# A mixture-of-experts router: one scan over a whole block for the rank among equal logits

### What does this kernel compute?

```python
x = x + 0.5 * ffn(layernorm(x));  x = x + attn(layernorm(x));  x = x + 0.5 * ffn(layernorm(x))

def ffn(x):                                   # x: tokens x 256
    logits = x @ gate_w.T                     # tokens x 16
    topk_w, topk_idx = top_k(softmax(logits), 4)
    topk_w = topk_w / sum(topk_w)             # scores: topk_w at topk_idx, else 0
    act = silu(x @ w1[e]) * (x @ w3[e])       # for each expert e
    return sum_e scores[:, e] * (act @ w2[e])
```

### What does the change do?

The eight scans of a block, each over the 16 experts of one tile and begun from that tile's number of logits above, become one scan over all 128 elements of a partition, whose running sum is multiplied by a zero at the first expert of each tile. This scan starts from 0 and stands in `compare`; `choose` adds the number above in one instruction over the block. The tile `resets` holds the zeros and ones.

```diff
--- before.py
+++ after.py
@@ -265,6 +265,7 @@
         score = sb("score", [P, BT, E], F32)
 
         ones = sb("ones", [P, E * BT], F32)
+        resets = sb("resets", [P, BT, E], F32)
         steps_of_128 = sb("steps_of_128", [P, BT], F32)
         slot_numbers = sb("slot_numbers", [P, SLOT_TILES], F32)
         counts = sb("counts", [P, E, BT], F32)
@@ -670,6 +671,8 @@
         def _(dve):
             steps = Steps(dve, steps_sem)
             dve.memset(ones[:, :], 1.0)
+            steps.then(dve.memset(resets[:, :, :], 1.0))
+            dve.memset(resets[:, :, 0:1], 0.0)
             dve.memset(counted[:, 0:1, 0:1], 0.0)
             dve.memset(tile_ends[:, 0:1], 0.0)
             for i in range(BT):
@@ -727,13 +730,13 @@
                 least = top8[:, :, TOP_K - 1:TOP_K].broadcast_to([P, BT, E])
                 dve.tensor_tensor(above[:, :, :], logit[:, :, :], least, ALU.is_gt)
                 steps.then(dve.tensor_tensor(equal[:, :, :], logit[:, :, :], least, ALU.is_equal))
+                dve.tensor_tensor_scan(place[:, :, :].rearrange("p i e -> p (i e)"), resets[:, :, :].rearrange("p i e -> p (i e)"),
+                                       equal[:, :, :].rearrange("p i e -> p (i e)"), 0.0, ALU.mult, ALU.add)
                 steps.then(dve.tensor_reduce(n_above[:, :], above[:, :, :], AX.X, ALU.add))
 
             def choose(b):
-                for i in range(BT):
-                    ins = dve.tensor_tensor_scan(place[:, i, :], ones[:, 0:E], equal[:, i, :], n_above[:, i:i + 1],
-                                                 ALU.mult, ALU.add)
-                steps.then(ins)
+                steps.then(dve.tensor_tensor(place[:, :, :], place[:, :, :],
+                                             n_above[:, :].rearrange("p (i a) -> p i a", a=1).broadcast_to([P, BT, E]), ALU.add))
                 steps.then(dve.scalar_tensor_tensor(equal[:, :, :], place[:, :, :], float(TOP_K), equal[:, :, :],
                                                     ALU.is_le, ALU.mult))
                 if b >= 2:
```

### What did one profiled run look like?

How to read it: one execution, slowest core, us unless ns; L and a number is a source line. 1 busy time by engine, 2 the same in 40 slices (tenths; PEclk the granted TensorE clock), 3 DMA queues, 4 the chain that set the end, 5 groups by cost and what they waited for, 6 DMA issues and landing times. The chain is left out here.

```text
span 1547.0 us, 30284 instructions
## 1 busy us (share of the span) xinstructions
PE 1405.2 (91%) x9668; PEld 952.0 (62%) x9668; DVE 1038.6 (67%) x2828; ACT 776.2 (50%) x1317; POOL 640.8 (41%) x679
## 2 busy tenths in 40 slices
PE   4899999999978768999999999999698999999997
PEld 3777888988856622333333333333377888898886
DVE  5765636366788668888888788786167564444667
ACT  4413566555135523676566566567461245655530
POOL 3371342777644460223222232223235407077665
PEclk9999999999989967999999999999789999999999
DMA  7741566888326920353334343300131227588873
GB/s 255 246 190 59 178 201 192 263 256 247 105 59 172 226 89 1 47 72 50 43 43 65 41 63 43 42 3 2 46 105 62 95 77 247 156 259 253 252 232 109
DMA packets 159212, 198.95 MB, mean 129 GB/s; under 512 B 18180, under 2 KB 132440, under 8 KB 159064
## 3 DMA queue, kind: packets, MB, share of 16 engines
q1 hardware_dynamic: 140632, 146.67, 36.4%
q0 software_dynamic: 18432, 50.36, 10.3%
HBM read 105.21 MB, written 91.49 MB: 127 GB/s over the span
## 5 line engine op out<-in xcount | busy, mean ns | idle before, releaser
L1626 ACT ACTIVATE attn_prob<-attn_b_ps 128x1024 f32<-128x1024 f32 (+3 forms) x352 | 304.1, 870 | 204.6 <-PE attn_b_ps L1832 203.4
L505 POOL DMA_INDIRECT xs_dram<-ffn_xn,ffn_index x192 | 190.2, 990 | 253.1 <-DVE ffn_index L780 196.8
L1812 PE MATMUL attn_a_ps<-k_rows,q_rows 96*128 96x512 bf16 (+3 forms) x768 | 246.5, 349 | 23.9 <-DVEq L1664 7.3
L1677 DVE CUSTOM_DVE_ANT_0 attn_scored<-attn_a_ps,mask_wide 128x384 bf16<-128x384 f32 (+2 forms) x384 | 202.7, 556 | 43.3 <-PE attn_a_ps L1812 37.6
L519 POOL DMA_INDIRECT ffn_gathered<-ys_dram,ffn_index x192 | 195.4, 1018 | 82.5 <-issue 56.0
L1566 POOL TENSOR_SCALAR_AFFINE_SELECT attn_prob<-attn_prob 128x512 f32<-128x512 f32 x128 | 81.2, 636 | 348.6 <-ACT attn_prob L1626 346.3
L824 DVE TENSOR_TENSOR ffn_xs_lo<-ffn_xt_ps,ffn_xs_hi 128x512 fp32r<-128x512 f32 x144 | 97.7, 679 | 154.8 <-ACT ffn_xs_hi L596 154.2
L1682 DVE TENSOR_REDUCE attn_max_a<-attn_a_ps 128x1 f32<-128x512 f32 (+1 forms) x272 | 180.8, 688 | 28.8 <-PE attn_a_ps L1812 24.5
L1832 PE MATMUL attn_b_ps<-q_rows,k_rows 98*128 98x512 bf16 (+3 forms) x768 | 187.8, 333 | 0.3 <-ACT attn_prob L1626 0.3
L1856 PE MATMUL attn_o_ps<-attn_prob,attn_v_now 128*17 128x256 f32 (+1 forms) x2560 | 188.0, 367 | 0.0
L1812 PEld LDWEIGHTS attn_a_ps<-k_rows,q_rows 96*128 96x128 bf16 x768 | 69.5, 98 | 190.1 <-DVE attn_max_a L1682 70.2
(11 more groups left out here) (209 smaller groups left out, 2619.7 us busy)
## 6 DMA issues: line engine op xcount, KB each, us to landing
ffn_xs<-xs_dram SPq DMA_DIRECT2D x138, 256.0 KB, 3.5
ys_dram<-ffn_y SPq DMA_DIRECT2D x138, 256.0 KB, 2.8
xs_dram<-ffn_y SPq DMA_DIRECT2D x16, 768.0 KB, 10.9
qk_parts<-proj_cut SPq DMA_DIRECT2D x32, 384.0 KB, 3.1
k_rows<-qk_parts SPq DMA_DIRECT2D x96, 128.0 KB, 4.9
q_rows<-qk_parts SPq DMA_DIRECT2D x96, 128.0 KB, 7.4
ffn_w_stage<-in_L_ffn_w_dram SPq DMA_DIRECT2D x64, 128.0 KB, 2.4
x_res<-in_L_attn_x_dram SPq DMA_DIRECT2D x4, 1024.0 KB, 8.3
```

Of the source, the lines that this page charges most:

```text
L505: pool.indirect_dma_start(xs_dram[(b + 1) % 2], bass.IndirectOffsetOnAxis(index[:, b, i, k:k + 1], 0), xn[:, b % 2, i, :], None, bounds_ch ...
L1626: act.activation(prob[PROB[kt]][:, h:h + heads, prob_at(kt, kt * P):prob_at(kt, S)], b_ps[:, slot, :].rearrange("p (h t) -> p h t", h=head ...
L1677: ins = dve.tensor_tensor_reduce(out=scored[:, bank, part], in0=a_ps[:, bank, part], in1=mask_wide[:, HALF - keys:HALF], scale=1.0, scalar ...
L1812: ins = pe.matmul(a_ps[:, bank, i * keys:end], q_rows[q][0:SROWS, h0 + i, qt * P:(qt + 1) * P], k_rows[q][0:SROWS, h0 + i, first:first + k ...
```

### How fast was the old version?

| | before |
|---|---|
| time, median of 3 runs | 1553.34 us (1551.98 to 1553.5) |
| span of the profiled execution | 1547.0 us |
| TensorE matmul busy | 1405.2 us (91%) |
| VectorE busy | 1038.6 us (67%), 2828 instructions |
| ScalarE busy | 776.2 us (50%) |
| GpSimd busy | 640.8 us (41%) |

### What was predicted before the run?

TensorE was taken to bound the stages where the change acts. Block 1's 0.75 us in each of two FFNs (1.5 us) plus the slot stage's small gain summed to 1.5 to 2.3 us: 1551.6 us expected, between 1547.5 and 1555.5.

### What happened to the run time?

New time over old: 0.9962, so close to no change.

| | before | after |
|---|---|---|
| time, median of 20 runs each | 1552.11 us (1545.14 to 1555.36) | 1544.3 us (1539.53 to 1551.04) |
| span of the profiled execution | 1547.0 us | 1543.9 us |
| VectorE busy | 1038.6 us, 2828 instructions | 1030.4 us, 2784 instructions |
| TensorE matmul busy | 1405.2 us | 1403.4 us |

The ratio is 0.9962, with an interval of 0.9949 to 0.9976: 5.9 us less, between 3.7 and 7.9; the two medians of the table lie 7.8 us apart. Single executions spread over some 10 us, so the two profiled spans, which differ by 3.1 us, are one draw of each. What the change did is read from the places where it acts.

What follows compares the result with a forecast made beforehand.

Steps and rivals of the forecast that it cites:

- at most 0.2 us for each of the four routings: Slot stage: TensorE starts its next matmul without idle time, 0.2 us after the cut, so each routing gains at most that.
- `choose` gets about 0.95 us shorter in the slot stage: Slot stage, VectorE: eight scans of 1.26 us leave `choose`, one addition of 0.29 us stays; about 0.95 us shorter.
- the addition would share the stall against GpSimd in block 1: Block 1's `choose`: about 1.9 of the scans' 2.96 us look like a stall on GpSimd's subtraction, which the addition would share.
- TensorE's wait for the mask fall by 0.75 us: Block 1, each FFN: addition ends near 1163.0 instead of 1163.77 us, about 0.75 us off the path; 1.5 us for both.
- an addition that does not stall: Block 1's `choose`: if the addition did not stall, each block 1 would give over 2 us; time near 1548.
- The way to the other side: `compare`, both FFNs: scan meets a GpSimd subtraction, waits over 2 us, delays the gate; near 1556 (slower by over 0.2%: 0.11).

### Why was the prediction wrong?

The kernel became 5.9 us faster (3.7 to 7.9; 1552.11 to 1544.3 us) where 1.5 to 2.3 us had been forecast, with 1551.6 us as the likeliest time and a range down to 1547.5 us.

**The main cause of the gain is the slot stage**, which the prediction had counted as almost nothing. With the one scan in the slot stage alone the kernel took 0.9942 of the time before (0.9921 to 0.9962); with the one scan in the dense stage alone 1.0003 (0.9977 to 1.0029). The slot pair whose products follow `choose` (from its first product to the first of the next pair) takes 3.1 to 3.6 us instead of 4.0 to 4.1, four times: 3.4 us in sum. The two halves are not told apart as sharply as the ratios look, because the executions with the dense stage alone had a lower mean granted clock (0.9565) than those of the kernel before (0.9579) and with the slot stage alone (0.9586). An estimate from the 63 executions of the kernel before, of either stage alone and of the one scan kept in `choose`, with the same straight line in the granted clock for each (1.2 us for 0.001), puts the slot stage alone 6.1 us and the dense stage alone 1.9 us below the kernel before, each give or take 2 us. It takes the clock as given, although idle time may itself move it.

The steps, one by one:

- **The failed step: "at most 0.2 us for each of the four routings" of the slot stage, because TensorE starts its matmuls there without idle time, 0.2 us after the cut that follows `choose`** (the cut is VectorE's making of the low part of the next pair's rows). It measured 0.85 us each (3.40 / 4). The matmuls were indeed not late. But TensorE's sequencer, too, passes the wait for the cut before it can go on: behind it come the register operations for the pair's products and then two loads of expert numbers for the next pair. From the end of the cut to the second load's check this took 2.53 to 2.61 us, while the products kept the array busy for 1.65 us from the first one on. So the second load ran behind the products instead of under them: a gap of 0.72 to 0.81 us behind the pair, with "issue" as its releaser. With the cut done about 1.2 us ahead, three of the four gaps are gone and one is 0.25 us. With the two loads moved ahead of the wait, no gap followed the products and the pairs took 3.1 us with eight scans as well as with one, though with eight the cut still came only 0.15 to 0.16 us ahead: the gap hangs on those loads. (With eight scans TensorE then stood 0.13 to 0.59 us ahead of these pairs until the cut ended, and the whole kernel became slower, by a ratio of 1.0151.) On the lead of the sequencer: the Trainium skill, "TensorE: Matmul & The Clock Gate", part "What happens when you issue a matmul", says that the sequencer pops the next instruction as soon as it has handed one to the engine. The trace agrees, in that the loads after the change are done at 1259.3 us while products of their pair still run.
- **That `choose` gets about 0.95 us shorter in the slot stage** was right: from the first scan to the cut it took 1.83 us before (1340.50 to 1342.33), and 0.86 us after from the addition on.
- **That the addition would share the stall against GpSimd in block 1, and TensorE's wait for the mask fall by 0.75 us**, was right in kind and nearly in size: the addition took 2.03 us against a subtraction of 2.35 us, and the idle time fell by 0.92 us, from 3.75 to 2.83. (For an addition that does not stall a time near 1548 us had been named; the measured time lies even below it, but the addition did stall, so that case is not what happened.) That this comes off the time in full is not shown: 0.9 us twice lies inside the interval of the run with the dense stage alone, and so does nothing. With the count moved so that the idle time fell to 1.52 us, the kernel took 1.0003 of the time before (0.9979 to 1.0028), as TensorE then waited for VectorE's additions instead. The Trainium skill, "SBUF — State Buffer", section "SBUF: two separate sides", says that VectorE's operations with two SBUF inputs and GpSimd's share a port that one of them holds for a whole instruction. The trace agrees: 2.03 us where the same addition takes 0.28 us in the slot stage.
- **The way to the other side, the scan meeting a subtraction in `compare`**, came about in block 0 (2.52 us instead of 0.42), where the addition behind it then ran free and the mask was ready 4.2 us after the first step of `compare`, against 4.5 before. In block 1 the scan came ahead of the subtraction and took 0.42 us.

Of the 5.9 us the four pairs and the two idle times would give 5.2 (3.40 + 0.89 + 0.92), if both counted in full. With the slot stage alone the ratio gives 9.0 us less and the estimate at equal granted clock 6.1, both more than its four pairs of 3.84 us; where the rest lies is open.

### What carries over to other kernels?

A wait that holds up no matmul can still cost a gap behind it: ask how far ahead it was met. Where an engine's sequencer reads registers behind a wait, compare that work with the work on the array that covers it: what it is longer by is the lead that the wait needs. Here, as an estimate from the traces, it was about 2.55 us against 1.65, so 0.9 us; leads of 0.72 to 0.79 us left gaps of 0 to 0.20 us, one of 0.2 us left 0.72 to 0.81. Making another engine's work shorter ahead of such a wait pays until the gap is closed, and a gap with the releaser "issue" behind the wait is the sign. And a difference of a few microseconds between two single traces is to be set against what stays the same in the code: the stretch at the lower granted clock (1.2 GHz) behind block 1's idle time, 6.8 us before and 3.4 after, looked like a gain of the change until a kernel with the old code there showed 3.4 us too.

### What did the hardware show that was not expected?

- The two register loads of a pair, with the operations on what they read, keep TensorE's next matmul from starting when they come last: it began 0.05 to 0.06 us after the second one's check, in all four pairs. The 282 loads take 0.295 to 0.977 us, with a median of 0.302.
- This program on one core spreads over 20 us from execution to execution, and the granted clock goes with it. Of the twelve executions with the one scan in the dense stage alone, five at a mean granted clock of 0.959 to 0.962 took 1540.2 to 1548.2 us, and seven at 0.952 to 0.956 took 1551.3 to 1560.0 us.
